# Rotary attention ahead of a hybrid layer: the second group's rows loaded in one piece, and its first scores moved one program block forward

**Profiler page.** How to read it: one execution, slowest core, us unless ns; L and a number is a source line. 1 busy time by engine, 2 the same in 40 slices (tenths; PEclk the granted TensorE clock), 3 DMA queues, 4 the chain that set the end, 5 groups by cost and what they waited for, 6 DMA issues and landing times. The chain is left out here.

```text
span 1657.1 us, 25384 instructions
## 1 busy us (share of the span) xinstructions
PE 1520.1 (92%) x8968; PEld 1179.2 (71%) x8968; DVE 1119.1 (68%) x2853; ACT 814.6 (49%) x2108; POOL 393.0 (24%) x360
## 2 busy tenths in 40 slices
PE   3947999999898799999999999999999999999969
PEld 2834444443587688888888888888888888888757
DVE  5635777774376577677677677677767767767745
ACT  3510555556433455555555555556455555555521
POOL 4101100001253231322323133133133133131130
PEclk9977999999999899999999999999999999999979
DMA  3341533321100100100100010010010010000011
GB/s 145 98 127 28 68 40 40 44 36 53 42 29 1 39 27 1 39 14 13 34 6 26 1 39 26 1 39 27 1 39 27 1 39 18 10 1 1 1 45 51
DMA packets 43231, 54.53 MB, mean 33 GB/s; under 512 B 6368, under 2 KB 25056, under 8 KB 43104
## 3 DMA queue, kind: packets, MB, share of 16 engines
q1 hardware_dynamic: 42144, 52.52, 12.9%
q10 hardware_dynamic: 960, 0.39, 0.1%
HBM read 44.31 MB, written 8.39 MB: 32 GB/s over the span
## 5 line engine op out<-in xcount | busy, mean ns | idle before, releaser
L1690 ACT ACTIVATE prob<-prob,ab_neg_max 128x128 f32<-128x128 f32 (+7 forms) x256 | 201.1, 786 | 254.0 <-DVE ab_neg_max L1797 253.0
L1814 DVE TENSOR_TENSOR ab_pt_l<-ps,ab_pt_h 128x512 fp32r<-128x512 f32 x288 | 198.1, 688 | 73.7 <-ACT ab_pt_h L1718 72.9
L1718 ACT CAST ab_pt_h<-ps 128x512 fp32r<-128x512 f32 x288 | 171.6, 598 | 109.2 <-PE ps L1603 108.6
L1797 DVE CUSTOM_DVE_ANT_0 prob<-ps,rel 128x512 f32<-128x512 f32 (+3 forms) x256 | 146.1, 571 | 100.8 <-PE ps L52 100.0
L1019 DVE TENSOR_REDUCE ra_part_max<-ps 128x1 f32<-128x128 f32 (+1 forms) x336 | 164.9, 551 | 50.0 <-PE ps L919 32.3
L50 PE MATMUL ps<-ab_w_h,ab_xt_h 128*128 128x512 f32 (+1 forms) x512 | 186.3, 364 | 6.6 <-DVE ab_v_l L1834 6.0
L1603 PE MATMUL ps<-ident,prob 128*128 128x128 f32 x1152 | 173.5, 273 | 5.8 <-DVE ab_qt_l L1806 4.5
L1822 DVE TENSOR_SCALAR prob<-prob,ab_recip 128x128 f32<-128x128 f32 (+7 forms) x256 | 168.5, 658 | 9.1
L52 PE MATMUL ps<-ab_w_h,ab_xt_l 128*128 128x512 f32 (+1 forms) x512 | 174.1, 340 | 0.0
L51 PE MATMUL ps<-ab_w_l,ab_xt_h 128*128 128x512 f32 (+1 forms) x512 | 173.5, 339 | 0.0
L1603 PEld LDWEIGHTS ps<-ident,prob 128*128 128x128 f32 x1152 | 138.0, 140 | 26.7 <-DVE ab_qt_l L1806 5.8
(11 more groups left out here) (252 smaller groups left out, 3462.8 us busy)
## 6 DMA issues: line engine op xcount, KB each, us to landing
f_raw<-in_wqkv SPq DMA_DIRECT2D x32, 384.0 KB, 3.8
f_raw<-in_wbo SPq DMA_DIRECT2D x32, 256.0 KB, 2.6
parts<-pa_stage SPq DMA_DIRECT2D x12, 256.0 KB, 3.0
parts<-f_raw SPq DMA_DIRECT2D x12, 256.0 KB, 3.4
ra_q_st<-parts SPq DMA_DIRECT2D x24, 128.0 KB, 6.1
ra_k_st<-parts SPq DMA_DIRECT2D x24, 128.0 KB, 6.5
ra_first_rows<-parts SPq DMA_DIRECT2D x24, 128.0 KB, 7.1
ra_first_rows<-parts SPq DMA_DIRECT2D x84, 32.0 KB, 1.9
```

The lines of the kernel that those rows point to most:

```text
L1690: act.activation(prob[:, t % 2, h, 0:w], prob[:, t % 2, h, 0:w], ACT.Exp, bias=neg_max[:, t % 2, h, pieces_per_head(t % NT) - 1:pieces_per ...
L1718: act.copy(pt_h[:, n % PT, :], ring_bank("p", u, j)).then_inc(pt_high, 1)
L1797: dve.tensor_tensor_reduce(out=prob[:, t % 2, h, k0:k1], in0=ps[:, n % 2, a:b], in1=const["rel"][:, SLIDE - i * P + k0:SLIDE - i * P + k1] ...
L1814: dve.tensor_tensor(pt_l[:, n % PT, :], ring_bank("p", u, j), pt_h[:, n % PT, :].bitcast(F32), ALU.subtract).then_inc(emptied, 1)
```

**Timings so far.**

- median of 3 runs: 1658.74 us (1657.24 to 1659.19)
- the profiled execution: 1659.02 us, span 1657.1 us
- busy, whole span: PE 1520.1 us (92%), DVE 1119.1 (68%), ACT 814.6 (49%), POOL 393.0 (24%)
- 100 to 110 us: PE 4.13 us busy, granted clock 0.87; DMA share 0.23
- 110 to 120 us: PE 0.00 us busy, granted clock 0.50; DMA share 0.64
- 120 to 130 us: PE 4.63 us busy, granted clock 0.50; DMA share 0.32
- 150 to 160 us: PE 2.27 us busy, granted clock 0.59; DMA share 0.01
- 160 to 170 us: PE 8.86 us busy, granted clock 0.50; DMA share 0.84

**Task.**

```python
xq, xk, xv = (x @ w.T for w in (wq, wk, wv))          # x: layernorm of (1, 1024, 512)
xq, xk = rotary_pos_emb(xq), rotary_pos_emb(xk)       # 32 heads of 16
scores = jnp.einsum('bqhd,bkhd->bhqk', xq, xk) * scale
scores = jnp.where(causal, scores, NEG_INF)
probs = softmax(scores)
out = jnp.einsum('bhqk,bkhd->bqhd', probs, xv) @ wo.T
```

**Patch.** The second group's rows are no longer loaded by quarters between the first group's. All their columns are loaded by twelve DMAs on SyncE's queue once the first group's last quarter has been issued. ScalarE issues no loads any more and waits for no store there. The second group's first 18 pieces and their maxima move from the head of the attention block to the end of the projection block: two ahead of the turned maxima, sixteen behind them. The maxima are turned into PSUM bank 6 instead of 4. `a_pieces_before` is the old local function, moved out.

```diff
-    def load_rows(self, queue, b, h, sides=(0, 1)):
-        cols = slice(2 * h * P, 2 * (h + 1) * P)
+    def load_rows(self, queue, b, cols, done):
...
             for dst, n, a in ((self.q_st[b], 0, qa), (self.k_st[b], 1, ka)):
-                if n in sides:
-                    queue.dma_start(dst[at, :, cols], rows[a][n, b][:, :, cols]
-                                    ).then_inc(self.loaded[1] if b else self.rows_in[h], 16)
+                queue.dma_start(dst[at, :, cols], rows[a][n, b][:, :, cols]).then_inc(done, 16)
...
+    def score_next(self, pe, first, end):
+
+        for n in range(first, end):
+            hh, i, c, (k0, k1) = A_PIECES[n]
+            if n == 0:
+                pe.wait_ge(self.loaded[1], 16 * 2 * len(A_TERMS))
+            pe.wait_ge(self.credited["piece_max"], 1 + len(A_PIECES) + n + 1 - len(A_PIECE_BANKS))
+            out = self.ps[:, A_PIECE_BANKS[n % len(A_PIECE_BANKS)], 0:k1 - k0]
+            last_span = k1 == P * (i + 1)
+            last = pe.matmul(out, self.q_st[1][0:A_ROWS, hh, i * P:(i + 1) * P], self.k_st[1][0:A_ROWS, hh, k0:k1],
+                             start=True, stop=not last_span)
+            if last_span:
+                last = pe.matmul(out[:, k1 - k0 - P:k1 - k0], self.const["ident_bf"][:, :], self.mask[:, :],
+                                 start=False, stop=True)
+            last.then_inc(self.credited["piece_scored"], 1)
...
+    def max_of_next(self, dve, first, end):
+        for n in range(first, end):
+            hh, i, c, (k0, k1) = A_PIECES[n]
+            u = hh * NT + i
+            dve.wait_ge(self.credited["piece_scored"], 1 + len(A_PIECES) + n + 1)
+            dve.tensor_reduce(self.part_max[:, c, u:u + 1], self.ps[:, A_PIECE_BANKS[n % len(A_PIECE_BANKS)], 0:k1 - k0],
                               AX.X, ALU.max).then_inc(self.credited["piece_max"], 1)
...
-                sides = (0, 1) if h + 1 < NT // 2 else (0,)
-                first.load_rows(sp, 0, h, sides)
-                first.load_rows(sp, 1, h, sides)
+                first.load_rows(sp, 0, slice(2 * h * P, 2 * (h + 1) * P), first.rows_in[h])
+            first.load_rows(sp, 1, slice(0, T), first.loaded[1])
             first.store_max(sp)
             sp.wait_ge(first.max_in[0], 16 * A_PARTS)
-            sp.wait_ge(first.loaded[1], 16 * 2 * len(A_TERMS) * (NT // 2))
+            sp.wait_ge(first.loaded[1], 16 * 2 * len(A_TERMS))
...
+            first.score_next(pe, 0, 2)
             first.turn_max(pe)
+            first.score_next(pe, 2, a_pieces_before(A_SHIFT))
...
             take_values(1)
-            act.wait_ge(stored[1], 16 * 6 * (NT // 4))
-            first.load_rows(act, 0, NT // 2 - 1, (1,))
-            first.load_rows(act, 1, NT // 2 - 1, (1,))
             for i in range(2, NT):
                 take_values(i)
...
             first.split_max(dve)
+            first.max_of_next(dve, 0, 2)
             first.take_max(dve)
+            first.max_of_next(dve, 2, a_pieces_before(A_SHIFT))
...
-            for n in range(pieces_before(SHIFT)):
-                piece(1, n)
...
-            for n in range(pieces_before(SHIFT)):
-                max_of_piece(1, n)
```

More of the change, by code:

```diff
@@ L419, with a_pieces_before @@
 A_FIRST = sorted(A_PIECES, key=lambda piece: piece[1])
+A_LAST_PIECE = 17
+A_SHIFT = 6
+A_PIECE_BANKS = (4, 5, 7)
+def a_pieces_before(t):
+    total = sum(k1 - k0 + W // 4 for _, _, _, (k0, k1) in A_PIECES)
+    n, width = 0, 0
+    while n < len(A_PIECES) and width * A_LAST_PIECE < t * total:
+        width += A_PIECES[n][3][1] - A_PIECES[n][3][0] + W // 4
+        n += 1
+    return n
 class FirstMaxima:
@@ L493, in score_pieces @@
             last.then_inc(self.credited["piece_scored"], 1)
+    def score_next(self, pe, first, end):
[12 more added lines that the diff above has]
+            last.then_inc(self.credited["piece_scored"], 1)
     def turn_max(self, pe):
         pe.wait_ge(self.credited["link"], 1 + A_LINKS)
-        pe.transpose(self.ps[0:A_PARTS * A_UNITS, 4, 0:P // 2].bitcast(BF16),
+        pe.transpose(self.ps[0:A_PARTS * A_UNITS, 6, 0:P // 2].bitcast(BF16),
                      self.max_part[:, :, :].rearrange("p a u -> p (a u)"),
@@ L511, in max_of_pieces @@
             dve.tensor_reduce(self.part_max[:, c, u:u + 1], self.ps[:, self.BANKS[n % len(self.BANKS)], 0:k1 - k0],
+                              AX.X, ALU.max).then_inc(self.credited["piece_max"], 1)
+    def max_of_next(self, dve, first, end):
[4 more added lines that the diff above has]
+            dve.tensor_reduce(self.part_max[:, c, u:u + 1], self.ps[:, A_PIECE_BANKS[n % len(A_PIECE_BANKS)], 0:k1 - k0],
                               AX.X, ALU.max).then_inc(self.credited["piece_max"], 1)
@@ L531, in take_max @@
         dve.tensor_copy(self.max_rows[0:A_PARTS * A_UNITS, :],
-                        self.ps[0:A_PARTS * A_UNITS, 4, 0:P // 2].bitcast(BF16)).then_inc(self.credited["max_out"], 1)
+                        self.ps[0:A_PARTS * A_UNITS, 6, 0:P // 2].bitcast(BF16)).then_inc(self.credited["max_out"], 1)
 def rotary_projection_block(nc, ctx, norm, weights, xt_h, xt_l, w_h, w_l, v_all, o_all, spare, stage_room, first, const, ps, parts_dram, x_in):
@@ L777, in rotary_attention_block @@
     NP = len(PIECES)
-    LAST_PIECE = 17
     SPLIT_AT, MAX_AT = 17, 18
@@ L781, in rotary_attention_block @@
     LINKS = A_LINKS
-    PIECE_BANKS = (4, 5, 7)
-    SHIFT = 6
+    PIECE_BANKS = A_PIECE_BANKS
+    SHIFT = A_SHIFT
     with ExitStack() as own:
@@ L818, in loads_of @@
         def loads_of(g):
-            return g // A_BUFS + (NT // 2 if g % A_BUFS == 1 else 1) - (1 if g % A_BUFS == 0 else 0)
+            return g // A_BUFS + 1 - (1 if g % A_BUFS == 0 else 0)
         def count(each, g, n):
             return 1 + each * g + n
[L825 to L832, removed]
         def jobs_at(tau, lag):
@@ L987, in _ @@
                 if g + 1 < NGA:
-                    for n in range(pieces_before(t), pieces_before(t + 1)):
+                    for n in range(a_pieces_before(t), a_pieces_before(t + 1)):
                         piece(g + 1, n)
```

**After the run.** The kernel now needs 1.6% less time.

The changed kernel takes 1631.56 us (median of 4 runs, 1630.3 to 1632.57); beside it the kernel before took 1658.48 us (4 runs). The ratio is 0.9841, with a 95% interval of 0.9829 to 0.9853: by it 26.4 us faster, 24.4 to 28.4. The two medians lie 26.9 us apart, the two profiled executions (1659.02 and 1630.95 us) 28.1 us.

What follows compares the result with a forecast made beforehand. The prediction took TensorE to be held up by the rotary row loads, not arithmetic, where the change acts. It summed 21.2 + 2.8 + 3 = 27 us and forecast 1632 us, range 1628 to 1638.

Steps and rivals of the forecast that it cites:

- the largest wait of TensorE goes whole: At the value matmuls, TensorE's 21.2 us wait for ScalarE's copies of the values was to vanish, gaining 21.2 us.
- ScalarE waited for late stores: ScalarE stands idle before its value copies because its program waits for the last stores before issuing half the last loads.
- SyncE's issues of second-group loads made them late: Last rotated tile is split at 95.5 us, but SyncE, still issuing second-group loads, starts storing it at 112.1 us.
- the last quarter's rows would be there at about 112 us: Last stores at about 97 us, 7 us to completion, twelve loads in 5.5 us; TensorE wants the rows near 121 us.
- TensorE without the gap would run the values at full clock: First value matmuls after the gap ran at 0.63 us each, half clock; without the gap about 2.8 us more back.
- the clock term: The 2.8 us expected back from value matmuls no longer running at half clock after the gap.
- the pieces' move gains about 3 us at the block's end: Second group's pieces fill the storing of the maxima; first scores come some 8.5 us behind split and copy, 3 us gained.
- the second group's rows land in time: Rows expected at about 122 us, 9 us ahead of need; landing only near 158 us would leave 1659 us or above.
- nothing behind gives the lead back: Stages behind the block's end depend on nothing earlier, so the shift was to last to the end.

**Why the prediction held, and which of its terms did not.**

The main cause: before, SyncE issued the second group's row loads between the first group's, 11.1 us for 24 of both, so that the last stores of the rotated rows started at 112.1 us although their data was split at 95.5 us. ScalarE's program waited for those stores before it could copy further values, and TensorE stood still for 21.2 us. With the second group's loads behind the first group's last quarter, the stores start at 93.4 us and that wait is gone, even with ScalarE's wait for the stores put back (1632.45 us). Moving the rows alone brought the kernel from 1657.1 to 1633.84 us; moving the pieces alone brought 1654.5 us. With the second group's loads behind but still in quarters it took 1634.06 us, so their place brings nearly all of it, and the one large load some 2.5 us.

- That the largest wait of TensorE goes whole: right. TensorE starts the fifth tile's values at 103.7 us instead of 125.4.
- That ScalarE waited for late stores, and that SyncE's issues of second-group loads made them late: right. With the wait put back into the changed kernel the time was 1632.45 us and TensorE waited for no copy. With ScalarE freed of its wait and its loads and the old order kept, it was 1639.45 us: there the stores started at 111.9 us, and TensorE waited 7.2 us for the rows behind them.
- That the last quarter's rows would be there at about 112 us, ahead of TensorE near 121 us: right. TensorE began those pieces at 119.8 us, right behind the values, without a wait. The stores took 8.3 us instead of 7, but started 3.6 us earlier than estimated; with twelve loads issued by about 107.3 us and 1.8 us to landing at the median, I estimate the rows at about 109 us.
- That TensorE without the gap would run the values at full clock, worth 2.8 us: the mechanism is right, the size is not a fixed one. In the profiled pair the lead grows from 21.6 to 24.4 us over the first pair of tiles. In the trace of before the granted clock then fell to half a second time, among the pieces that follow, and the next pair of tiles lost another 1.5 us; the changed kernel held a clock of 1.00 over that whole stretch. The prediction had no term for that, and it doesn't belong to the change: with the pieces moved alone, rows and queues as before, TensorE waited 21.4 us all the same, and then full clock came back sooner and stayed. From the fifth tile's values to the maxima of tiles 5 and 6 that execution took 7.4 us, the trace of before 8.8 us and the changed kernel 6.1 us. So the clock term was 4.3 us in one execution and 1.3 us in another, where the prediction had 2.8.
- That the pieces' move gains about 3 us at the block's end: the size was right for the first scores (from the maxima's copy to them 8.8 us instead of 12.0), but the prediction took it for kept, and not all of it is. TensorE is granted half its clock on both sides of the boundary. The first matmul at full clock comes 5.1 us behind the first scores where it came 3.4 us behind them before, the first steps of scores run slower, and 0.8 us is given back by the second group's maxima. With the pieces moved alone it was 1.3 us. The net is some 2 to 2.4 us. That the move itself delays the full clock is not shown: with only ScalarE freed of its wait and loads, and no piece moved, it came 5.1 us behind the first scores too.
- That the second group's rows land in time: right. The DMA engines had moved the last of them by about 121 us (122 estimated), and TensorE's first piece of that group, at 128.3 us, waited 2.0 us for VectorE and not for rows. The margin was about 7 us where 9 were estimated. With 48 loads instead of twelve, SyncE issued the last of them at about 131.9 us, and TensorE did wait for them, 6.3 us.
- That nothing behind gives the lead back: right. It is 28.3 us at the second group's maxima and 28.1 us at VectorE's last instruction.

The predicted 27 us stand beside 26.4 by the timed ratio, 26.9 between the medians and 28.1 in the profiled pair. The wait of 21.2 us is the mechanism; that the sum came this close is in part luck, as the clock term measured 4.3 or 1.3 us for 2.8, and of the pieces' 3 us some 2 to 2.4 were kept.

Windows (us, busy time and count of PE, PEld, DVE, ACT, POOL, then granted clock, DMA share, GB/s; PEld is TensorE's weight load) show the clock of these stretches, in the kernel before among the pieces and values of tiles 5 to 8 and from the first scores on:

```profile
134.00:146.00 12.00, 10.98 (x50) 7.32 (x49) 6.99 (x16) 1.25 (x3) 0.00 (x0) 0.86 0.00 0
...
168.70:173.00 4.30, 4.30 (x25) 2.50 (x24) 3.10 (x7) 1.58 (x2) 1.44 (x1) 0.59 1.06 141
```

and in the changed kernel:

```profile
109.50:120.20 10.70, 9.68 (x51) 6.29 (x49) 6.99 (x16) 1.35 (x3) 0.00 (x0) 1.00 1.08 117
120.20:129.40 9.20, 5.88 (x28) 1.82 (x25) 9.13 (x16) 0.40 (x1) 0.00 (x0) 0.90 0.06 6
129.40:139.60 10.20, 7.47 (x28) 2.83 (x28) 9.35 (x24) 0.00 (x0) 0.05 (x1) 0.50 0.02 4
139.60:144.00 4.40, 4.26 (x19) 2.41 (x20) 1.73 (x4) 1.56 (x2) 4.28 (x6) 0.50 0.68 184
144.00:150.00 6.00, 5.18 (x45) 2.90 (x43) 5.20 (x11) 3.41 (x5) 5.00 (x3) 0.94 1.08 130
```

In the changed kernel the clock is full where values and pieces follow each other, and at half from 129.4 until about 144.5 us, across the boundary, in and behind the stretch where VectorE's maxima set the pace and TensorE has gaps.

ScalarE's loads had spared SyncE the issue of twelve DMAs (5.6 us at 119.1 us in the trace of before). The Trainium skill's page "DMA: Bandwidth & Descriptors", section "Rules for kernel authors", says of spreading DMAs over issuing engines that "it only saves sequencer issue time". The trace agrees: with these twelve back on SyncE, its last 24 loads took 11.1 us to issue where twelve had taken 5.5. The saving cost more than it was worth, as the wait ahead of ScalarE's loads, together with their issue, kept it idle for 28.7 us ahead of its next copy: with the loads back on SyncE and ScalarE freed, the kernel was 17.7 us faster.

**What to carry to other kernels.**

When an engine waits for a copy, follow the chain through the copying engine's program to the queue that holds it up: here TensorE's 21.2 us led through ScalarE to stores that lay behind loads nobody needed yet. Put in a queue first what the next stage waits for; a load for the stage after next belongs behind it even if its data is ready sooner. Filling a drain at a block's end with the next block's pieces is worth the overlap, but price what runs behind it at the clock that is granted there.

**What the hardware showed beyond that.**

The moment at which TensorE's full clock comes back differs from one execution to the next. After the same idle stretch of 21 us, two executions of kernels whose code is the same up to there went on with the same matmuls. In the trace of before:

```profile
125.37 0.80 PE L50 MATMUL ps<-a_w_h,wo 128*128 128x512 f32 x1 [21.23 <-ACT v_all L679]
...
130.65 0.63 PE L50 MATMUL ps<-a_w_h,wo 128*128 128x512 f32 x1
130.89 0.58 ACT L679 COPY v_all<-ps 128x512 f32<-128x512 f32 x1 [5.09 <-PE ps L52]
131.08 0.47 PE L51 MATMUL ps<-a_w_l,wo 128*128 128x512 f32 x1
```

and with the pieces moved alone:

```profile
125.88 0.80 PE L50 MATMUL ps<-a_w_h,wo 128*128 128x512 f32 x1 [21.40 <-ACT v_all L718]
...
128.18 0.63 PE L52 MATMUL ps<-a_w_h,a_xt_l 128*128 128x512 f32 x1
128.60 0.47 PE L50 MATMUL ps<-a_w_h,wo 128*128 128x512 f32 x1
```

At 1.2 GHz a matmul here shows 0.63 us, at 2.4 GHz 0.39 us. One execution ran thirteen of them at half clock (125.4 to 131.1 us), the other six (125.9 to 128.6 us). In the second the clock also did not fall again among the pieces that follow:

```profile
134.00:146.00 12.00, 10.71 (x54) 6.59 (x53) 8.54 (x20) 1.17 (x2) 0.00 (x0) 1.00 0.00 0
```

From the maxima of tiles 5 and 6 to those of tiles 7 and 8 it took 10.45 us (133.27 to 143.72) instead of 11.93 (134.15 to 146.08). So the copy of the maxima came at 154.4 us, for 156.8 in the trace of before. A difference of 2.3 us between single traces is thus in reach of this alone. That the profiled pair lies 28.1 us apart and the medians 26.9 is a matter of such single executions: the profiled one of before lies 0.5 us above its median, that of the changed kernel 0.6 us below. The Trainium skill's page "TensorE: Matmul & The Clock Gate", section "What's actually happening", says of the number of matmuls at half clock that "it's run-variable". By that, the traces agree: thirteen and six.

Behind the block's boundary, where all seven traces run the same scores, the moment varies too. The later the first matmul at full clock comes, the later the second group's maxima are copied:

| kernel | first scores to first matmul at full clock, us | first exponential to the second group's copy, us |
|---|---|---|
| rows moved alone | 2.3 | 20.2 |
| before | 3.4 | 20.7 |
| ScalarE freed of its wait and loads, old order of loads | 5.1 | 21.5 |
| changed | 5.1 | 21.5 |
| changed, ScalarE's wait put back | 6.0 | 22.0 |
| changed, second group's rows still in quarters | 6.4 | 22.0 |
| pieces moved alone | 6.5 | 22.0 |

The four traces with the pieces moved lie at the late end, but the one where only ScalarE was freed lies there too.
